# An attention layer and a mixture-of-experts layer on eight cores: the 100 warm-up matmuls left out

## The edit

All 100 units W0.w* are taken out of SCHEDULE, and with them TensorE's function warm and its entry. The order of all other units is as before. The diff, the list cut to its first lines:

```diff
-W0.w0 W0.w1 W0.w2 W0.w3 W0.w4 W0.w5 W0.w6 W0.w7 W0.w8 W0.w9 W0.w10 W0.w11 W0.w12 A0.proj A1.proj A0.gf W0.w13 W0.w14
-W0.w15 W0.w16 W0.w17 W0.w18 W0.w19 W0.w20 W0.w21 W0.w22 W0.w23 W0.w24 W0.w25 A0.kt A0.pt0 A1.gf A1.kt W0.w26 A0.pt1
-A1.pt0 W0.w27 W0.w28 W0.w29 A1.pt1 A0.gp A1.gp A0.y0 A0.y1 A0.pt2 A0.pt3 A1.y0 A1.y1 A1.pt2 A0.dv A0.yt0 A0.yt1
-W0.w30 A0.kty0 W0.w31 W0.w32 W0.w33 W0.w34 W0.w35 A0.kty1 A0.kty2 A0.ht0 A0.ht1 W0.w36 W0.w37 W0.w38 A1.pt3 A0.ht2
-W0.w39 W0.w40 W0.w41 W0.w42 W0.w43 W0.w44 W0.w45 A0.ok0 A0.ok1 A0.softmax0 A1.dv A0.softmax1 A1.yt0 A1.yt1 A1.kty0
-A1.kty1 A0.qet0 A0.r0 A0.qet1 A1.kty2 A0.r1 A0.r2 A1.ht0 A1.ht1 A0.r3 A0.ov0 A1.ht2 A1.ok0 A1.ok1 A1.softmax0
-A1.softmax1 A0.ov1 A0.og A1.qet0 A1.r0 A1.qet1 A1.r1 A1.r2 A1.r3 A1.ov0 A0.ot W0.w46 W0.w47 W0.w48 W0.w49 A0.pr
-A0.x1 A2.proj A1.ov1 A2.gf A1.og A2.kt A2.pt0 W0.w50 W0.w51 W0.w52 W0.w53 W0.w54 A2.pt1 W0.w55 A1.ot A2.gp A1.pr
-A2.y0 W0.w56 W0.w57 W0.w58 W0.w59 W0.w60 W0.w61 W0.w62 W0.w63 W0.w64 A2.y1 A1.x1 A2.pt2 B0.x1c W0.w65 W0.w66 W0.w67
-W0.w68 W0.w69 W0.w70 W0.w71 W0.w72 W0.w73 W0.w74 A2.pt3 W0.w75 W0.w76 B0.nht B0.pqk A2.dv A2.yt0 A2.yt1 A2.kty0
-A2.kty1 A2.kty2 A2.ht0 A2.ht1 W0.w77 W0.w78 W0.w79 W0.w80 W0.w81 W0.w82 W0.w83 A2.ht2 A2.ok0 W0.w84 A2.ok1
-A2.softmax0 A2.softmax1 W0.w85 W0.w86 W0.w87 W0.w88 W0.w89 W0.w90 A2.qet0 W0.w91 W0.w92 B0.sc0 B0.sc1 B0.sc2 W0.w93
-A2.r0 B0.sc3 B0.sc4 A2.qet1 B0.sc5 B0.sc6 B0.sc7 B0.sc8 B0.sc9 B0.sc10 A2.r1 B0.sc11 A2.r2 A2.r3 A2.ov0 W0.w94
-W0.w95 W0.w96 B0.mt W0.w97 W0.w98 W0.w99 A2.ov1 B0.s0 B0.s1 B0.s2 B0.s3 B0.s4 B0.av0 B0.s5 B0.s6 B0.s7 B0.s8 A2.og
...
+A0.proj A1.proj A0.gf A0.kt A0.pt0 A1.gf A1.kt A0.pt1 A1.pt0 A1.pt1 A0.gp A1.gp A0.y0 A0.y1 A0.pt2 A0.pt3 A1.y0 A1.y1
+A1.pt2 A0.dv A0.yt0 A0.yt1 A0.kty0 A0.kty1 A0.kty2 A0.ht0 A0.ht1 A1.pt3 A0.ht2 A0.ok0 A0.ok1 A0.softmax0 A1.dv
+A0.softmax1 A1.yt0 A1.yt1 A1.kty0 A1.kty1 A0.qet0 A0.r0 A0.qet1 A1.kty2 A0.r1 A0.r2 A1.ht0 A1.ht1 A0.r3 A0.ov0 A1.ht2
+A1.ok0 A1.ok1 A1.softmax0 A1.softmax1 A0.ov1 A0.og A1.qet0 A1.r0 A1.qet1 A1.r1 A1.r2 A1.r3 A1.ov0 A0.ot A0.pr A0.x1
+A2.proj A1.ov1 A2.gf A1.og A2.kt A2.pt0 A2.pt1 A1.ot A2.gp A1.pr A2.y0 A2.y1 A1.x1 A2.pt2 B0.x1c A2.pt3 B0.nht B0.pqk
+A2.dv A2.yt0 A2.yt1 A2.kty0 A2.kty1 A2.kty2 A2.ht0 A2.ht1 A2.ht2 A2.ok0 A2.ok1 A2.softmax0 A2.softmax1 A2.qet0 B0.sc0
+B0.sc1 B0.sc2 A2.r0 B0.sc3 B0.sc4 A2.qet1 B0.sc5 B0.sc6 B0.sc7 B0.sc8 B0.sc9 B0.sc10 A2.r1 B0.sc11 A2.r2 A2.r3 A2.ov0
+B0.mt A2.ov1 B0.s0 B0.s1 B0.s2 B0.s3 B0.s4 B0.av0 B0.s5 B0.s6 B0.s7 B0.s8 A2.og A2.ot B0.av1 A2.pr A2.x1 B0.s9 B0.s10
+B0.av2 B0.s11 A3.proj B0.av3 B0.tr0 B0.tr1 B0.at A3.gf A3.kt B0.pr2 B0.nh2 A3.pt0 B0.lg A3.pt1 A3.gp B0.gate B0.gt
...
@@ -855,13 +849,8 @@
                 last.then_inc(s_y_ps, 1)
 
-            def warm(_, n):
-
-                mm(bank[7][:, 0:128], wfg, wv)
-
             pe.wait_ge(s_proj_in, 16)
             in_order({
-                ("W", "w"): warm,
                 ("A", "proj"): proj, ("A", "gf"): gf, ("A", "kt"): kt, ("A", "pt"): pt, ("A", "gp"): gp, ("A", "dv"): dv_,
                 ("A", "yt"): yt, ("A", "kty"): kty, ("A", "ht"): ht, ("A", "ok"): ok, ("A", "qet"): qet,
                 ("A", "r"): r, ("A", "ov"): ov, ("A", "ot"): ot, ("A", "pr"): pr,
...
```

More of the change, by code:

```diff
@@ L74 @@
-A2.kty1 A2.kty2 A2.ht0 A2.ht1 W0.w77 W0.w78 W0.w79 W0.w80 W0.w81 W0.w82 W0.w83 A2.ht2 A2.ok0 W0.w84 A2.ok1
-A2.softmax0 A2.softmax1 W0.w85 W0.w86 W0.w87 W0.w88 W0.w89 W0.w90 A2.qet0 W0.w91 W0.w92 B0.sc0 B0.sc1 B0.sc2 W0.w93
-A2.r0 B0.sc3 B0.sc4 A2.qet1 B0.sc5 B0.sc6 B0.sc7 B0.sc8 B0.sc9 B0.sc10 A2.r1 B0.sc11 A2.r2 A2.r3 A2.ov0 W0.w94
-W0.w95 W0.w96 B0.mt W0.w97 W0.w98 W0.w99 A2.ov1 B0.s0 B0.s1 B0.s2 B0.s3 B0.s4 B0.av0 B0.s5 B0.s6 B0.s7 B0.s8 A2.og
-A2.ot B0.av1 A2.pr A2.x1 B0.s9 B0.s10 B0.av2 B0.s11 A3.proj B0.av3 B0.tr0 B0.tr1 B0.at A3.gf A3.kt B0.pr2 B0.nh2
@@ L79 @@
[L79 to L98, removed]
@@ L99 @@
-M3.up13 M3.up14 M3.up15 M3.gelu6 M3.b2 M3.down0 M3.gelu7 M3.down1 M3.down2 M3.down3 M3.down4 M3.down5 M3.down6
-M3.down7 M3.down8 M3.down9 M3.down10 M3.down11 M3.down12 M3.down13 M3.down14 M3.down15 M3.end0 M3.end1
+A0.proj A1.proj A0.gf A0.kt A0.pt0 A1.gf A1.kt A0.pt1 A1.pt0 A1.pt1 A0.gp A1.gp A0.y0 A0.y1 A0.pt2 A0.pt3 A1.y0 A1.y1
+A1.pt2 A0.dv A0.yt0 A0.yt1 A0.kty0 A0.kty1 A0.kty2 A0.ht0 A0.ht1 A1.pt3 A0.ht2 A0.ok0 A0.ok1 A0.softmax0 A1.dv
+A0.softmax1 A1.yt0 A1.yt1 A1.kty0 A1.kty1 A0.qet0 A0.r0 A0.qet1 A1.kty2 A0.r1 A0.r2 A1.ht0 A1.ht1 A0.r3 A0.ov0 A1.ht2
@@ new lines @@
+B0.av2 B0.s11 A3.proj B0.av3 B0.tr0 B0.tr1 B0.at A3.gf A3.kt B0.pr2 B0.nh2 A3.pt0 B0.lg A3.pt1 A3.gp B0.gate B0.gt
+B1.x1c A3.y0 A3.y1 A3.pt2 M0.up0 M0.up1 B1.nht A3.pt3 B1.pqk A3.dv A3.yt0 A3.yt1 M0.up2 M0.gelu0 A3.kty0 A3.kty1
+A3.kty2 M0.up3 M0.up4 A3.ht0 A3.ht1 A3.ht2 B1.sc0 B1.sc1 B1.sc2 A3.ok0 M0.gelu1 B1.sc3 B1.sc4 M0.up5 A3.ok1
+A3.softmax0 B1.sc5 A3.softmax1 B1.sc6 B1.sc7 M0.up6 M0.up7 A3.qet0 A3.r0 A3.qet1 B1.sc8 A3.r1 M0.up8 M0.up9 B1.sc9
+B1.sc10 B1.sc11 A3.r2 A3.r3 A3.ov0 M0.gelu2 M0.up10 M0.up11 M0.gelu3 B1.mt A3.ov1 M0.gelu4 M0.up12 M0.gelu5 B1.s0
@@ new lines @@
+M0.up13 M0.up14 B1.s1 B1.s2 B1.s3 B1.s4 B1.av0 B1.s5 B1.s6 B1.s7 B1.s8 B1.av1 B1.s9 B1.s10 B1.av2 A3.og B1.s11 A3.ot
+M0.up15 B1.av3 M0.gelu6 M0.b2 B1.tr0 B1.tr1 M0.down0 A3.pr M0.gelu7 M0.down1 B1.at M0.down2 B1.pr2 M0.down3 M0.down4
+B1.nh2 M0.down5 B1.lg M0.down6 M0.down7 A3.x1 M0.down8 B1.gate M0.down9 M0.down10 B1.gt B2.x1c M0.down11 M0.down12
+B2.nht B3.x1c M0.down13 B2.pqk M0.down14 M0.down15 B3.nht M0.end0 M0.end1 M1.up0 M1.up1 M1.up2 M1.gelu0 B2.sc0 B2.sc1
+B2.sc2 B2.sc3 M1.up3 B2.sc4 B2.sc5 M1.up4 B2.sc6 M1.gelu1 M1.up5 M1.up6 B2.sc7 B2.sc8 B2.sc9 M1.up7 M1.up8 B2.sc10
@@ new lines @@
+M1.up9 M1.gelu2 B2.sc11 M1.up10 M1.up11 B2.mt M1.gelu3 M1.gelu4 M1.up12 M1.gelu5 M1.up13 B3.pqk B2.s0 B2.s1 M1.up14
+M1.up15 B2.s2 B2.s3 B2.s4 B2.av0 B2.s5 B2.s6 M1.gelu6 M1.b2 M1.down0 M1.gelu7 B2.s7 M1.down1 M1.down2 M1.down3 B3.sc0
+B3.sc1 M1.down4 B3.sc2 B3.sc3 M1.down5 B3.sc4 B3.sc5 B3.sc6 B2.s8 B2.av1 B3.sc7 B3.sc8 B3.sc9 B2.s9 M1.down6 B2.s10
+B2.av2 B2.s11 M1.down7 M1.down8 B3.sc10 B3.sc11 M1.down9 B2.av3 M1.down10 B2.tr0 B2.tr1 B3.mt M1.down11 B2.at
+M1.down12 B2.pr2 M1.down13 B3.s0 M1.down14 B3.s1 B3.s2 B3.s3 B2.nh2 M1.down15 M1.end0 B3.s4 B2.lg M1.end1 M2.up0
@@ new lines @@
+M2.up1 B2.gate B3.av0 B3.s5 B3.s6 M2.up2 B3.s7 B3.s8 M2.gelu0 M2.up3 B3.av1 B3.s9 M2.up4 M2.gelu1 M2.up5 B3.s10 M2.up6
+M2.up7 B3.av2 M2.up8 M2.up9 B3.s11 M2.gelu2 M2.up10 M2.up11 M2.gelu3 B3.av3 M2.gelu4 M2.up12 M2.gelu5 M2.up13 B2.gt
+M2.up14 M2.up15 B3.tr0 B3.tr1 M2.gelu6 M2.b2 M2.down0 B3.at M2.gelu7 M2.down1 M2.down2 M2.down3 M2.down4 M2.down5
+M2.down6 B3.pr2 M2.down7 M2.down8 B3.nh2 M2.down9 M2.down10 B3.lg M2.down11 M2.down12 M2.down13 B3.gate M2.down14
+M2.down15 M2.end0 M2.end1 M3.up0 M3.up1 M3.up2 M3.gelu0 M3.up3 M3.up4 M3.gelu1 M3.up5 M3.up6 M3.up7 M3.up8 M3.up9
@@ L101 @@
+M3.gelu2 B3.gt M3.up10 M3.up11 M3.gelu3 M3.gelu4 M3.up12 M3.gelu5 M3.up13 M3.up14 M3.up15 M3.gelu6 M3.b2 M3.down0
+M3.gelu7 M3.down1 M3.down2 M3.down3 M3.down4 M3.down5 M3.down6 M3.down7 M3.down8 M3.down9 M3.down10 M3.down11
+M3.down12 M3.down13 M3.down14 M3.down15 M3.end0 M3.end1
 """
```

## The program it belongs to

```python
# x: (32, 256, 128), float32
x = layernorm(x + attn(x, Wq, Wk, Wv, Wf1, Wf2, Wg1, Wg2, Wo, norm_w))
x = layernorm(x + ffn(x, ...))
# attn: gated slot attention, H = 8 heads of DK = 16, M = 64 slots
#   q, k = silu(x @ Wq), silu(x @ Wk); v = x @ Wv
#   log_f = log_sigmoid(x @ Wf1 @ Wf2); s = 1 - exp(log_f)
#   scan 1: hk = hk * exp(g_t) + k_t s_t^T; ok_t = q_t hk;  qv = softmax(ok)
#   scan 2: hv = hv * exp(g_t) + s_t v_t^T; ov_t = qv_t hv
#   out = ov * sigmoid(x @ Wg1 @ Wg2), RMS-normed per head, * norm_w, @ Wo
# ffn: nx = layernorm(x); x += causal attention of 16 heads of 8, @ Wo + bo
#   nx2 = layernorm(x); top 2 of 8 experts by nx2 @ gate_W, softmax of the two
#   each expert: gelu(nx2 @ fc1 + b1) @ fc2 + b2, F = 512; x + weighted sum
```

## Where the time went without the edit

| | |
|---|---|
| time, median of 3 runs (range) | 481.74 us (478.75 to 487.69) |
| span of the profiled execution, slowest core (all cores) | 478.4 us (465.0 to 478.4) |
| TensorE matmuls busy | 407.6 us (85%), 2588 recorded |
| TensorE weight loads busy | 301.4 us (63%) |
| VectorE / ScalarE / GpSimd busy | 269.6 / 150.4 / 87.2 us |
| share of TensorE in the chain that ended last | 70% |
| mean granted TensorE clock, dies 0 and 1 | 0.865, 0.870 |

### One profiled run, no edit

How to read it: one execution, slowest core, us unless ns; L and a number is a source line. 1 busy time by engine, 2 the same in 40 slices (tenths; PEclk the granted TensorE clock), 3 DMA queues, 4 the chain that set the end, 5 groups by cost and what they waited for, 6 DMA issues and landing times.

```text
span 478.4 us, 6554 instructions; the slowest of 8 cores (465.0 to 478.4 us)
## 1 busy us (share of the span) xinstructions
PE 407.6 (85%) x2588; PEld 301.4 (63%) x2588; DVE 269.6 (56%) x717; ACT 150.4 (31%) x198; POOL 87.2 (18%) x125
## 2 busy tenths in 40 slices
PE   5869999878999995782999997649888999987995
PEld 5628787855977453371657677525655576787685
DVE  0357655366668124674466447736954277766853
ACT  1771201053110336131003671111370226912420
POOL 5661302281120213220010110700000000000000
PEclk9999975899799667686559999965995599999999
DMA  7000000003820000025000000250050000000000
GB/s 162 25 1 1 1 1 0 1 22 105 275 47 1 2 12 0 0 24 44 0 1 0 3 1 1 27 51 1 2 66 2 1 3 13 1 1 1 11 1 11
DMA packets 11098, 11.09 MB, mean 23 GB/s; under 512 B 892, under 2 KB 10300, under 8 KB 10812
## 3 DMA queue, kind: packets, MB, share of 16 engines
q1 hardware_dynamic: 11068, 10.68, 11.2%
HBM read 6.90 MB, written 0.52 MB: 16 GB/s over the span
## 4 chain that ended last, share of the span: by engine, by line
PE 70%; DVE 13%; DMA 6%; SPq 4%; issue 3%; ACT 2%; POOL 1%; POOLq 0%; DVEq 0%; ACTq 0%
PE ps L507 66%; DMA Qst_attn<-parts_attn 4%; DVE hx L1199 4%; SPq L477 2%; SPq L475 2%; DMA arena<-arena 1%; PE ps L632 1%; DVE arena L924 1%; DMA k_proj<-in_k_proj 1%; PE ps L584 1%; DVE arena L912 1%; DVE arena L934 1%; DVE nmax_attn L1108 1%; DMA Qst_attn<-mT_attn 1%; DVE nh_attn L891 1%
## 5 line engine op out<-in xcount | busy, mean ns | idle before, releaser
L507 PE MATMUL ps<-arena 128*128 128x128 f32 (+11 forms) x578 | 88.8, 322 | 9.7 <-DMA arena<-arena 3.1
L507 PEld LDWEIGHTS ps<-arena 128*128 128x128 f32 (+4 forms) x578 | 61.7, 182 | 23.7 <-issue 13.7
L1199 DVE TENSOR_SCALAR hx<-ps,fc1bs 128x256 f32<-128x256 f32 x128 | 55.0, 478 | 20.2 <-PE ps L507 20.0
L507 PE MATMUL ps<-fc2s,hx 128*128 128x128 f32 (+1 forms) x536 | 66.3, 280 | 0.0
L507 PEld LDWEIGHTS ps<-fc2s,hx 128*128 128x128 f32 (+1 forms) x536 | 63.6, 196 | 0.5 <-issue 0.2
L507 PE MATMUL ps<-nx2T_attn,fc1s 128*128 128x256 f32 x192 | 53.4, 423 | 0.3 <-DVE hx L1199 0.3
L1361 ACT ACTIVATE hx<-hx 128x1024 f32<-128x1024 f32 x32 | 32.8, 1052 | 37.2 <-DVE hx L1199 37.2
L507 PEld LDWEIGHTS ps<-nx2T_attn,fc1s 128*128 128x128 f32 x192 | 39.0, 215 | 6.8 <-issue 0.9
L1211 DVE SCALAR_TENSOR_TENSOR acc<-ps,gatesm,acc 128x128 f32<-128x128 f32 x64 | 21.9, 347 | 32.4 <-PE ps L507 32.1
L507 PE MATMUL ps<-k_masks 128*128 128x256 bf16 (+1 forms) x96 | 36.9, 384 | 0.0
L1108 DVE TENSOR_REDUCE nmax_attn<-ps 128x2 f32<-128x512 f32 (+1 forms) x36 | 23.5, 684 | 17.3 <-PE ps L507 17.1
(11 more groups left out here) (312 smaller groups left out, 588.0 us busy)
## 6 DMA issues: line engine op xcount, KB each, us to landing
fc1s<-in_fc SPq DMA_DIRECT2D x1, 2048.0 KB, 7.4
fc2s<-in_fc SPq DMA_DIRECT2D x1, 2048.0 KB, 12.5
Qst_attn<-parts_attn SPq DMA_DIRECT2D x18, 64.0 KB
Kst_attn<-parts_attn SPq DMA_DIRECT2D x18, 64.0 KB
arena<-arena SPq DMA_DIRECT2D x12, 64.0 KB
out_dram<-xo SPq DMA_DIRECT2D x4, 128.0 KB, 1.8
k_gates<-in_k_gates SPq DMA_DIRECT2D x1, 453.0 KB, 5.9
arena<-in_x_T SPq DMA_DIRECT2D x3, 128.0 KB, 2.4
```

The lines of the kernel that those rows point to most:

```text
L507: return nc.tensor.matmul(o, l, r, start=start, stop=stop, skip_group_check=onto)
L1199: last = V.tensor_scalar(hx[:, e, f, :], bank[6 + (u + 1) % 2][:, k * N:(k + 1) * N], fc1bs[:, e * FC + f:e * FC + f + 1], None, ALU.add)
```

## Timing with the edit

Slower: a run takes 2.4% more time than it did.

| | before | without the warm-ups |
|---|---|---|
| time, median of 4 runs (range) | 480.25 us (477.14 to 487.69) | 492.14 us (490.37 to 494.10) |
| ratio, 95% interval | | 1.0243 [1.0182, 1.0304] |
| spans of the 8 cores, profiled execution | 465.0 to 478.4 us, mean 473.0 | 471.4 to 488.4 us, mean 482.4 |
| mean granted clock, dies 0 and 1 | 0.865, 0.870 | 0.824, 0.834 |

The account below looks back on a forecast made before the run. The prediction took the kernel as bound by TensorE over most of its span. From 481.7 us it took off 11 us for removed warm-up work and added 14 us for the lower clock: 485 us, range 474 to 498.

Parts of the forecast that it names:

- What is removed, about 25 us of TensorE time, mostly off the path: First 180 us: dropping the warm-ups removes about 25 us of TensorE time, of which 11 us shorten the kernel.
- the other 74 warm-ups: Warm-ups behind the first 26: some 17.4 us of TensorE time, 7 us counted as gain, ahead of waits on busy VectorE.
- the two clusters at the start: First 13 warm-ups, ahead of the first projection: 2.5 us saved; the 13 at 15.24 us, partly covering ScalarE's gate work: 1.5 us.
- The clock falls in more places: Pauses around 16, 45, 107 to 118 and 130 to 155 us get emptier, giving about 28 us more at 1.2 GHz.
- The pauses named at 16, 107 to 118 and 130 to 155 us: Places in the first 180 us, with one around 45 us, expected to be emptier without the warm-ups.
- 28 us more at 1.2 GHz in this stage, half of it lost: First 180 us: about 28 us more at 1.2 GHz, half lost where TensorE is the limit, 14 us; called the weakest term.
- The 1.5 times for narrow matmuls: Matmuls of 128x64 take 0.230 us each at the low clock against 0.154 at the high: 1.5 times, nearly twice for wider.
- What comes behind stays as it is: Behind the first 180 us: not stated; the sum holds no term for it.
- The other side, that the idle time near 28 us did not lower the clock before and need not now: Whole kernel: the clock falls where it falls today and no more, ending near 471 us; faster by over 2% had 0.16.
- The chances: Whole kernel: 0.16 faster by over 2%, 0.54 within 2%, 0.30 slower by over 2%.

## Looking back

### Why the kernel became slower, and which steps of the prediction held

The prediction was 485 us, 474 to 498, as a small loss: 11 us gained by what TensorE no longer does, 14 us lost to the clock. Measured were 492.14 us against 480.25.

**The main cause is TensorE's granted clock.** Without the warm-ups each core spends 162 us at 1.2 GHz instead of 122 (2 x (1 - granted clock) x span, mean over the cores of one execution). Cores of the same program that differ only in that time price it at 0.38 us per us in the kernel before (35.5 us more, 13.4 us longer) and at 0.40 after (42.0 and 17.0). Forty us more at 0.4 make 16 us. Against that, a core of before and a core of after with equal time at 1.2 GHz differ by 7.0 us in favour of the kernel after. 16 less 7 is 9, and the mean span of the cores rose by 9.4 us (473.0 to 482.4); all three are read from the same two executions, so that they close is no second proof. The runs are. Rivals were tried: with 100 matmuls of four columns in the same places, so with the same count and spacing, the kernel took 526.44 us, at a still lower clock (202 us at 1.2 GHz per core), so spacing did not make the gain. With the warm-ups put back in one part of the kernel, the clock and the length came back in the stretches that had them and not in the later ones without: with the last 54 alone the stretch from A2.kt to B0.nht took 17.3 us, none of it at 1.2 GHz, against 20.0 us with 10.7 at 1.2 GHz when all were out.

Which ones mattered: with only the last 70 the kernel took 479.10 us beside 479.35 for the kernel before, a ratio of 0.9989; with only the last 54 the ratio was 1.0096; with only the first 30 it was 1.0406 [1.0204, 1.0608], no better than with none (1.0243). The first 30 cost 5.5 us and save 4.4. Of the others, four stand out: between the units A0.ot and A2.kt, where W46 to W49 stand, all eight cores spent 13.7 us at 1.2 GHz when all warm-ups were out and none in every kernel that had these four at 128 columns, and the piece took 15.1 us against 9.1.

Step by step:

- *What is removed, about 25 us of TensorE time, mostly off the path.* The kind of the step was right, its share on the path too large. It counted 11 us, the two cores with equal clock show about 7, give or take 2. (Its sum for the other 74 warm-ups had a slip: at 0.24 us each they are 17.8 us, not 17.4. Nothing hangs on it.) The step counted 4.0 us for the two clusters at the start and measured were 5.3 (A0.kt at 13.1 us instead of 18.5, means of the cores); so the 7 us counted for the other 74 warm-ups were the part that was too much; by difference about 2 us are left for them. The kernel with 100 matmuls of four columns gives much the same: its cores took 26.1 us more than without any, 16 to 18 of it for 40 us more at 1.2 GHz and 8.1 ahead of A0.kt, which leaves the other 74 about 2 at most. That they mostly fill time in which TensorE waits for VectorE is the likely reason, but it was not measured by itself.
- *The clock falls in more places.* Right, and it is what decided: the stretch up to A0.yt lost 4.2 us, the one to A2.kt 8.6 us, the one to B0.nht 1.7 us and the one to B0.mt 4.9 us. The pauses named at 16, 107 to 118 and 130 to 155 us lie in three of these. Around 45 us nothing fell: all eight cores were at 2.4 GHz there. The dearest place was not named: 6.0 of the 8.6 us lie between A0.ot and A2.kt, at 95 to 110 us in the kernel after.
- *28 us more at 1.2 GHz in this stage, half of it lost.* This is the term that was mis-sized, and the prediction called it its weakest. Up to B0.mt it was 54 us more (79.8 against 25.5), twice the estimate. The half was a little too dear: 0.38 to 0.40. The 1.5 times for narrow matmuls was too cheap, since it compared two different kinds of them: the same 38 matmuls took 5.94 us at 2.4 GHz and 11.09 us at 1.2 GHz, 1.87 times.
- *What comes behind stays as it is.* It was assumed without saying. In fact the stretch from B1.nht to B1.mt, with no warm-ups in either kernel, became 3.4 us shorter, since 18.3 us of it were at 1.2 GHz instead of 29.9. In all, 4.6 us came back behind B0.mt. The stretch has two outcomes, even within one execution of one program: before, three cores took 52 us in it and five 58 to 59 us; after, seven took 52 to 53 and one 56.9. It was short, 52.1 to 53.3 us in the mean, in all three kernels without the last 23 warm-ups, and 55.4 to 56.6 us in all four that had them, wide or narrow. A late start is not enough: the kernel with narrow ones reached B1.nht last of all. Why it goes one way or the other stays open.
- *The other side, that the idle time near 28 us did not lower the clock before and need not now.* In the kernel after, on its slowest core, the clock falls at 22 us and is 0.50 in that same stretch, and six of the eight cores fall by 27 us. That it survived a pause with the warm-ups in front of it said nothing about the pause without them. The reading was also of one core: before, three of the other cores did fall, at 30 to 31 us.
- *The chances.* The likeliest case was within 2%, with 0.54, and slower by over 2% had 0.30. The ratio of 1.0243 lies in the latter, though its interval begins at 1.0182. The range held the time.

The Trainium skill, page "TensorE: Matmul & The Clock Gate", Part 1, says that the throttled state of the array is the default and that activity lifts it. The traces agree: the only levels in their clock records are 0.50 and 1.00, and from A0.kt to B0.mt the clock was lower in every stretch that had lost its warm-ups. That TensorE is occupied was not enough, as the matmuls of four columns show.

### What to carry to other kernels

Work that computes nothing can pay if it holds TensorE's clock through pauses: here 100 matmuls that cost 7 us held off 40 us at 1.2 GHz, which were worth 16. Judge such work by cluster, by the granted clock and length of the stretch that it stands in and of those behind it: the first 30 earned nothing, the last 23 added nothing that could be measured in the total, so nearly all of the gain must have come with the 47 between them, though no run kept just these. To price the clock, compare the cores of one execution, which run the same program at different clocks. Never read from one core alone where the clock falls: here it fell on some cores and not on others at the same place.

### What the runs showed of the hardware that was not expected

- Matmuls of 4 columns take TensorE as long as those of 128 (26 records in 2.96 against 3.06 us), but in their place the clock was lower than with nothing there: 202 us at 1.2 GHz per core, against 162.
- The clock rows give 1.00 from the start of the execution, yet the first matmuls are slow: 26 narrow ones take 5.71 us at 5.56 us and 2.96 us at 18.68 us. On that core the first clock record begins at 14.9 us, and on core 2 of the kernel before at 8.4 us; what lies ahead of it shows as 1.00. The rows of the first microseconds are not to be trusted, and the times at 1.2 GHz above leave them out.
- In one execution, the eight cores of the same program spread from 465.0 to 478.4 us, and the spread goes with the clock: 0.892 for the shortest and 0.858 for the longest. Between B1.nht and B1.mt they took either 52 us or 58 to 59.
